# A graph network on one core: one more tile of every sixth ring is picked by TensorE, and the norms run in another order

### What does this kernel compute?

```python
def reference(x, src, dst, etype, ew, W, b, gamma, beta, weight, w_comp, bias):
    # layer 0: deg = edges per destination, norm = deg[src]^-1/2 * deg[dst]^-1/2
    y = relu(segment_sum((x @ W)[src] * norm, dst) + b)
    x = layernorm(x + gamma * (y - mean(y)) * rsqrt(var(y) + eps) + beta)
    # layer 1
    coef = w_comp[etype]                              # edges x 8
    msg = sum(x[src] @ weight[k] * coef[:, k] for k in range(8)) * ew
    return layernorm(x + relu(segment_sum(msg, dst) + bias))
```

### What does the change do?

In every sixth ring (4, 10, 16 and 22) tile 13 is no longer gathered but picked by TensorE, with a one-hot buffer of its own (`oh_extra`) and a place in `G_odd` that no gather uses. The last ring's extra tile goes the same way. In the norms, the single last block comes first (`BACK`), the 25 blocks share five reciprocals and shifts instead of seven, the last four blocks are made by VectorE, and the batch norm's scale and shift are computed by a shorter chain, ahead of the split of the picks' indices.

```diff
+    EXTRA_AT = 4
+    BACK = (QH - 1,) + tuple(range(QH - 1))
+    LAST_OF = (0, 2, 4, 5, 6)
+    AHEAD = {3: 0, 4: 1, 6: 2}
...
     # GpSimd: which tiles a ring leaves out
-                                    ROW_TILE if u % GANG == GANG - 1 else RING)
+                                    (ROW_TILE,) if u % GANG == GANG - 1 else (EXTRA,) if u + 1 == EXTRA_AT else ())
...
     # TensorE
+            def extra_pick(w, e, ring):
+                pe.wait_ge(s_ohextra, w * EXTRAS + (e + 1))
+                pe.wait_ge(s_picked, (w * RINGS + ring) * 2 + 3)
+                for h in range(HB):
+                    last = t.matmul(misc[0][:, 0:3 * D], oh_extra[:, h, :],
+                                    Xparts[:, h, :, :].rearrange("p c f -> p (c f)"),
+                                    start=(h == 0), stop=(h == HB - 1))
+                last.then_inc(s_extra, 1)
...
                         if u < GANG - 1 or not before_last:
                             pe.wait_ge(s_S, (w * RINGS + i) * 2 + 6)
                             coefs(w * RINGS + i + 2)
                         through_bases(w, i, i, whole, 0)
+                        if m == EXTRA_AT - 1:
+                            extra_pick(w, two, i + 1)
...
     # VectorE
+            def extra_out(w, e):
+                dve.wait_ge(s_extra, w * EXTRAS + (e + 1))
+                v.tensor_reduce(G_extra, misc[0][:, 0:3 * D].rearrange("p (c f) -> p f c", c=3),
+                                AX_X, ALU.add).then_inc(s_extraout, 1)
...
+                        coefficients(w, i + 1, 0)
+                        picked_out(w, i + 1, 0)
+                        one_hot_of_sources(w, i + 2, 0)
+                        if m == EXTRA_AT:
+                            one_hot_of_extra(w, i + 1)
+                        coefficients(w, i + 1, 1)
+                        picked_out(w, i + 1, 1)
+                        one_hot_of_sources(w, i + 2, 1)
+                        weigh(w, i + 2)
+                        if m == EXTRA_AT:
+                            extra_out(w, two)
+                        add_tiles(w, i, i, range(RING), 0)
...
     # VectorE, the end of the row norm
+                reciprocal_and_shift(3)
+                reciprocal_and_shift(4)
+                dve.wait_ge(s_fshift, (layer + 1) * len(LAST_OF))
+                for h in range(HB - 5, HB - 1):
+                    v.tensor_scalar(to[:, h, :], Y[:, h, :], rstd[:, h:h + 1], shift[:, h:h + 1],
+                                    ALU.mult, ALU.add).then_inc(made, 1)
```

More of the change, by code:

```diff
@@ L86, in gnn_kernel @@
     STRIDE = -(-PAIRS // 4) * 4
-    assert HB == 4 * (QH - 1) + 1
+    assert HB == 4 * (QH - 1) + 1 and QH == 7
     assert NQ == 4 and RINGS * RING == TILES and (TILES - RING + PICKS[1] + 1) * P <= E
@@ L93, in gnn_kernel @@
     assert ACT_CHUNKS == (NQ + 1) * GANG and GANGS % 4 == 0
+    EXTRAS = GANGS // 2 + 1
+    assert EXTRA_AT % 2 == 0 and EXTRA_AT % GANG == 1
     assert HALF < EXTRA < PICKS[1] and EXTRA != ROW_TILE
@@ L190, in gnn_kernel @@
         G_odd = sb("G_odd", [P, RING, D], F32)
-        G_rows = [sb(f"G_rows{i}", [P, D], F32) for i in range(2)]
+        G_extra = G_odd[:, PICKS[0], :]
+        oh_extra = sb("oh_extra", [P, HB, P], BF16)
+        G_rows = [sb("G_rows0", [P, D], F32), G_odd[:, PICKS[1], :]]
         unit = sb("unit", [P, P], BF16)
@@ L233, in gnn_kernel @@
         bn_scale = sb("bn_scale", [P, 1], F32)
+        bn_inv = sb("bn_inv", [P, 1], F32)
         bn_shift = sb("bn_shift", [P, 1], F32)
@@ L281, in gnn_kernel @@
         s_x1 = sem("s_x1")
+        s_x1v = sem("s_x1v")
+        s_outrv = sem("s_outrv")
         s_x1b = sem("s_x1b")
@@ L344, in gnn_kernel, with quads_of, blocks_of @@
         halves = (slice(0, (HB + 1) // 2), slice((HB + 1) // 2, HB))
+        def quads_of(g_of):
+            return BACK[LAST_OF[g_of - 1] + 1 if g_of else 0:LAST_OF[g_of] + 1]
+        def blocks_of(g_of):
+            qs = quads_of(g_of)
+            return slice(4 * qs[0], min(4 * qs[-1] + 4, HB))
         def four(q):
@@ L413, in _ @@
                 e0 = ((RINGS - 1) * RING + EXTRA) * P
-                sp.dma_start(picks_i[RINGS + 1:RINGS + 2, n, :], src[e0:e0 + P].rearrange("(r x) -> r x", r=1)
+                sp.dma_start(picks_i[RINGS + EXTRAS:RINGS + EXTRAS + 1, n, :], src[e0:e0 + P].rearrange("(r x) -> r x", r=1)
                              ).then_inc(s_lpick, 16)
+                e0 = (EXTRA_AT * RING + EXTRA) * P
+                far = 2 * GANG * stride
+                last = e0 + (EXTRAS - 2) * far
+                sp.dma_start(picks_i[RINGS + 1:RINGS + EXTRAS - 1, n, :],
+                             src[e0:last].rearrange("(r x) -> r x", x=far)[:, 0:P]).then_inc(s_lpick, 16)
+                sp.dma_start(picks_i[RINGS + EXTRAS - 1:RINGS + EXTRAS, n, :],
+                             src[last:last + P].rearrange("(r x) -> r x", r=1)).then_inc(s_lpick, 16)
             e0 = (GANG * RING + ROW_TILE) * P
@@ L611, in normalise @@
             def normalise(layer, to, made):
-                for q in range(HB // 4):
-                    pool.wait_ge(s_fshift, layer * QH + q + 1)
-                    for h in range(4 * q + 2, 4 * q + 4):
+                for g_of in range(len(LAST_OF) - 1):
+                    pool.wait_ge(s_fshift, layer * len(LAST_OF) + g_of + 1)
+                    for h in (h for q in quads_of(g_of) if q < QH - 1 for h in range(4 * q + 2, 4 * q + 4)):
                         g.tensor_scalar(to[:, h, :], Y[:, h, :], rstd[:, h:h + 1], shift[:, h:h + 1],
@@ L758, in _ @@
             a.activation(bn_scale[:, :], bn_mv[:, 1:2], ACT.Sqrt, bias=eps_c[:, :]).then_inc(s_act, 1)
-            act.wait_ge(s_bn, 2)
-            for q in range(QH):
+            act.wait_ge(s_bn, 3)
+            for q in BACK:
                 hs, cols = four(q)
@@ L768, in picks_as_numbers, with root, rows @@
                 a.copy(unit[:, :], ident[:, :])
-                a.copy(picks[0:RINGS + 2, :, :, :], picks_hl[:, :, :, :]).then_inc(s_picks, 1)
+                a.copy(picks[0:RINGS + 1 + EXTRAS, :, :, :], picks_hl[:, :, :, :]).then_inc(s_picks, 1)
             def normalise(layer, to, made):
[L773 to L784, removed]
+                def root(g_of):
+                    hs = blocks_of(g_of)
+                    act.wait_ge(s_fev, layer * QH + LAST_OF[g_of] + 1)
+                    a.activation(rstd[:, hs], mv[:, hs, 1], ACT.Sqrt, bias=eps_c[:, :]).then_inc(s_froot, 1)
+                def rows(g_of, part=slice(None)):
+                    act.wait_ge(s_fshift, layer * len(LAST_OF) + g_of + 1)
+                    for h in (h for q in quads_of(g_of)[part] for h in range(4 * q, min(4 * q + 2, HB))):
+                        a.activation(to[:, h, :], Y[:, h, :], ACT.Identity, bias=shift[:, h:h + 1],
+                                     scale=rstd[:, h:h + 1]).then_inc(made, 1)
+                root(0)
+                if layer == 0:
+                    picks_as_numbers()
+                rows(0)
+                root(1)
+                rows(1)
+                root(2)
+                rows(2, slice(0, 1))
+                root(3)
+                rows(2, slice(1, 2))
+                root(4)
+                rows(3)
             normalise(0, Xs, s_x1)
@@ L980, in back @@
                 for q in range(QH):
-                    hs, cols = four(q)
+                    hs, cols = four(BACK[q])
                     n = layer * QH + q
@@ L996, in _, with sources @@
             pe.sem_inc(s_S, 2)
-            def sources(i, oh_done, extra=False):
+            def sources(i, oh_done, extra=()):
                 pe.wait_ge(s_ohpick, oh_done)
                 for part in range(2) if extra else ():
-                    t.matmul(misc[1][:, 2 * P:3 * P], unit[:, RINGS + 1:RINGS + 2].to_broadcast([P, P]),
+                    t.matmul(misc[1][:, 2 * P:3 * P], unit[:, bass.ds(RINGS + 1 + extra[0], 1)].to_broadcast([P, P]),
                              picks[:, part, 0, :], start=(part == 0), stop=(part == 1))
@@ L1035, in coefs, with tiles_of @@
                 last.then_inc(s_cmm, 1)
-            def tiles_of(w, i, odd, nth, quads, beside=False, plain=None, gang=None, buf=0, before_last=False,
-                         last_ring=False):
+            def extra_pick(w, e, ring):
[6 more added lines that the diff above has]
+                last.then_inc(s_extra, 1)
+            def tiles_of(w, i, odd, nth, quads, beside=False, plain=None, gang=None, buf=0, next_extra=(), extra=(),
+                         unpicked=0):
                 rows, landed = (G_odd, s_g_odd) if odd else (G, s_g)
@@ L1049, in tiles_of @@
                             pe.wait_ge(s_picked, (w * RINGS + i) * 2 + (PICKS.index(j) + 2))
-                        elif j == EXTRA and last_ring:
-                            pe.wait_ge(s_extraout, w + 1)
-                            source = G[:, j, :]
+                        elif j == EXTRA and extra:
```

(85 more changed lines are left out.)

52 lines of the change are left out of this document (33 added, 19 removed).

### What does the profiler show before the change?

How to read it: one execution, slowest core, us unless ns; L and a number is a source line. 1 busy time by engine, 2 the same in 40 slices (tenths; PEclk the granted TensorE clock), 3 DMA queues, 4 the chain that set the end, 5 groups by cost and what they waited for, 6 DMA issues and landing times.

```text
span 724.9 us, 20596 instructions
## 1 busy us (share of the span) xinstructions
PE 610.2 (84%) x5045; PEld 490.8 (68%) x5045; DVE 578.5 (80%) x1863; ACT 269.2 (37%) x626; POOL 505.7 (70%) x582
## 2 busy tenths in 40 slices
PE   2259999999996179998999999889899899999872
PEld 1239999999994156776777777667677667777752
DVE  8999999999958987778877877677777678777556
ACT  1657777777725741221122221122112111221114
POOL 2047777777787477777777777777777777777753
PEclk9559999999998579999999999999999999999985
DMA  6052222222220332222222232232222222222213
GB/s 171 3 178 72 79 76 77 79 77 76 80 54 0 90 81 67 72 70 70 69 72 70 68 77 73 58 76 77 68 70 68 71 68 71 69 71 67 69 28 89
DMA packets 37682, 52.98 MB, mean 73 GB/s; under 512 B 10565, under 2 KB 25558, under 8 KB 37606
## 3 DMA queue, kind: packets, MB, share of 16 engines
q0 software_dynamic: 17504, 35.88, 19.7%
q1 hardware_dynamic: 16352, 13.88, 6.2%
q10 hardware_dynamic: 3750, 2.44, 1.4%
HBM read 46.56 MB, written 5.60 MB: 72 GB/s over the span
## 4 chain that ended last, share of the span: by engine, by line
POOL 48%; DVE 24%; issue 21%; DVEq 2%; PE 2%; DMA 2%; ACT 1%; POOLq 1%; SPq 0%; ACTq 0%
POOL keys_room L631 23%; POOL G_odd L631 22%; DVE keys_room L1266 7%; DVE oh_src L1265 4%; POOL late L537 3%; DVE sum L1287 2%; DVE Y L1287 2%; DVE stats L1410 1%; DVEq L1287 1%; PE misc L1129 1%; DMA G_odd<-x_dram,idx 1%; DVE Y L1421 1%; DVE Y L1532 1%; DVE Xparts L1325 0%; DVE Xs L1316 0%
## 5 line engine op out<-in xcount | busy, mean ns | idle before, releaser
L1017 PE MATMUL misc<-Xparts,sum 128*128 128x384 bf16 x1300 | 232.3, 331 | 12.6 <-DVE keys_room L1437 12.6
L631 POOL DMA_INDIRECT keys_room<-x_dram,idx x178 | 170.4, 957 | 57.9 <-issue 57.6
L631 POOL DMA_INDIRECT G_odd<-x_dram,idx x177 | 167.0, 944 | 54.0 <-issue 54.0
L1428 DVE TENSOR_TENSOR sum<-misc,node_id 128x3200 bf16<-128x3200 f32 x53 | 184.6, 3483 | 10.4 <-PE misc L1005 9.8
L1017 PEld LDWEIGHTS misc<-Xparts,sum 128*128 128x128 bf16 x1300 | 128.5, 101 | 90.6 <-DVE keys_room L1437 16.2
L814 ACT COPY late<-ring_ps 128x384 f32<-128x384 f32 x104 | 49.7, 478 | 283.1 <-PE ring_ps L1064 268.5
L910 PE MATMUL z_ps<-room,Xparts 128*128 128x216 bf16 x1200 | 151.5, 258 | 1.5 <-DVE Y L1287 1.5
L537 POOL DMA_INDIRECT late<-xs_dram,idx x128 | 122.3, 956 | 40.0 <-issue 37.9
L729 ACT CAST room<-ring_ps 128x300 bf16<-128x300 f32 x288 | 114.1, 411 | 36.2 <-PE ring_ps L901 25.6
L910 PEld LDWEIGHTS z_ps<-room,Xparts 128*128 128x128 bf16 x1200 | 112.5, 98 | 11.6 <-DVE Y L1287 2.8
L1491 DVE TENSOR_TENSOR late<-late,z_ps 128x12 f32 x416 | 69.6, 167 | 52.2 <-DVE late L1491 1.2
(11 more groups left out here) (196 smaller groups left out, 545.3 us busy)
## 6 DMA issues: line engine op xcount, KB each, us to landing
G_rows<-x_dram SPq DMA_DIRECT2D x544, 0.5 KB
G_rows<-x_dram ACTq DMA_DIRECT2D x480, 0.5 KB
types<-in_edge_type_dram SPq DMA_DIRECT2D x28, 192.0 KB
keys_room<-x_dram,idx POOLq DMA_INDIRECT x178
G_odd<-x_dram,idx POOLq DMA_INDIRECT x177
late<-xs_dram,idx POOLq DMA_INDIRECT x128
types<-in_edge_type_dram SPq DMA_DIRECT2D x27, 64.0 KB
x_dram<-Xs SPq DMA_DIRECT2D x6, 256.0 KB
```

What stands on the lines that cost most here:

```text
L631: g.indirect_dma_start(rows[:, q, :], None, x1_dram[:, :], bass.IndirectOffsetOnAxis(ap=idx[:, 2 * odd + b, j:j + 1], axis=0)).then_inc(la ...
L1017: last = t.matmul(misc[0][:, 0:3 * D], oh_pick[:, n, h, :], Xparts[:, h, :, :].rearrange("p c f -> p (c f)"), start=(h == 0), stop=(h == H ...
L1428: v.tensor_tensor(oh_pick[:, n, :, :], misc[1][:, n * P:(n + 1) * P].unsqueeze(1).to_broadcast([P, HB, P]), node_id[:, :].unsqueeze(2).to_ ...
```

### What were the times without the change?

| what | value |
|---|---|
| median of 3 runs | 727.58 us (726.79 to 728.32) |
| the profiled execution | 726.76 us, span 724.9 us |
| TensorE busy | 610.2 us, 84% of the span |
| VectorE busy | 578.5 us, 80% |
| GpSimd busy | 505.7 us, 70% |
| ScalarE busy | 269.2 us, 37% |
| chain that ended last | GpSimd 48%, VectorE 24%, issue 21% |
| mean granted TensorE clock | 0.937 of full |

### What was predicted before the run?

Gathers were taken to pace the rings by 10 us; picks at +25 us use that up, leaving +15, less 1 for the last ring and 4 for the norms: +10 us, so 738 us, range 729 to 744.

### Faster or slower?

| | before | after |
|---|---|---|
| median | 727.18 us (725.12 to 729.32, 6 runs) | 758.8 us (757.23 to 760.28, 6 runs) |
| span of the profiled execution | 724.9 us | 755.4 us |

A forecast was written before the change was run, and what follows sets the result against it.

The forecast's parts named there:

- Gathers set the pace: In the rings, GpSimd's gathers were taken to set the pace, only 10 us ahead of TensorE and VectorE over 21 rings.
- The gathers that the change saves: On GpSimd, four gathers fewer were to save about 5 us, worth nothing once the 10 us are used up.
- The price of a pick: On the hand-over between TensorE and VectorE, each extra pick was to cost 6.3 us, four of them 25 us.
- Three terms of the sum: Within a pick's 6.3 us: comparison delaying the second coefficients about 2.5 us, bases 2.85 us, and 0.2 us at the end.
- the 25 matmuls: On TensorE, each extra pick was to add 25 matmuls of 0.179 us, 4.5 us, before VectorE's reduce.
- the cadence of a ring: For the hand-over of TensorE and VectorE, one ring was taken as 16.30 us, so 21 rings as 342.3 us.
- The last ring: In the last ring, the pick comes earlier and waits for no gather: -1 us.
- The norms: In the row norms, new block order, fewer reciprocals, four blocks on VectorE and a shorter batch chain: -4 us.

### Why the direction was right and the size far off

**Main cause, measured.** The four extra picks lie on the hand-over of rings between TensorE and VectorE. Taken out of the changed kernel alone, they bring it from 758.8 to 729.87 us, 28.9 of the 31.6 us. But they cost that much only together with a second thing: VectorE's new loop over six rings, at whose end it stalls, 3.16 us of idle time each time. With the loop written out and the picks kept the kernel took 739.0 us, and with the loop written out and no picks 729.9. So the picks cost 9 us in straight code and 29 us in the loop, and the loop costs nothing without picks and 20 us with them. Before the change, gathers paced the rings and waits for gathers hid whatever the hand-over of rings between TensorE and VectorE lost; the picks used up that slack, and from then on every stall of the two engines counted in full. The traces bear this out: rings 1 to 24 took 400.3 us (written out) and 402.2 us (six-ring loop) without picks, with waits for gathers in both, and 409.8 and 430.4 us with them, with none.

**Gathers set the pace, with about 10 us of slack.** The prediction had GpSimd's gathers 10 us ahead as the slower side. Right, and it decided the sign. The kernel before took 401.2 us for rings 1 to 24 where 24 rings at 16.30 us are 391.2. Without the picks three kernels with three forms of the loop all took 729.8 to 729.9 us. The gathers that the change saves, 5 us of GpSimd, were worth nothing, as forecast: the changed kernel waits for no gather in rings 1 to 24.

**The price of a pick: 6.3 us forecast, 9.5 measured.** The mechanism was the forecast one: the comparison delays the second coefficients, and the matmuls stand between the bases and VectorE's additions. The additions began 4.3 us after the bases' start at 332.37 us in the kernel before, and in the changed kernel, at its first pick, 343.78 - 333.46 = 10.3 us after it:

```profile
336.69 4.65 DVE L1491 TENSOR_TENSOR late<-late,z_ps 128x12 f32 x16
```

Three terms of the sum were too small. TensorE was held up 3.0 us, not 2.5 (ring 3: 18.76 us against 15.75). After its 2.63 us of idle time its granted clock was 0.66 over 5 us, and the bases took 4.30 us, not 2.85 (4.53 at the other three picks). And the additions began 1.36 us after the reduce, not 0.2. These are 0.5 + 1.45 + 1.2 = 3.1 us; the 25 matmuls, at 4.23 us and not 4.5, take 0.3 off, and the ring behind each pick adds 0.35. With the comparison cut to one block of 25 (the same matmuls behind it) the kernel took 743.45 us: the bases were back at 2.85 us, ring 3 at 15.92, and ring 4 stayed at 20.30 us. So the comparison and the slower clock behind it are about half of the price, the matmuls and the reduce the rest. The Trainium skill, page "TensorE: Matmul & The Clock Gate", section "What's actually happening", names the two states of 1.2 and 2.4 GHz and says that the throttled one is the default, which activity releases; the traces agree as far as 2.85 us at clock 1.00 and 4.30 us in a stretch of 0.66. The clock is no fixed part of the price: with VectorE's loop written out TensorE idled 2.63 us at each of the four picks too, but the bases took 4.16 and 4.12 us behind two of them and 2.85 and 2.86 behind the others, where the granted clock was 1.00.

**The step that failed: the cadence of a ring was taken as 16.30 us throughout, and the loop's form as free.** The prediction did not price VectorE's loop going from one ring to six at all. Two things came of it. A plain ring now takes 15.75 us, 13.2 us less in 24 rings. And each end of the loop costs 4.4 to 4.7 us in its ring, 14.4 us in all with the rings just behind. In the sum of the changed kernel the two nearly cancel, but the loop's form does not cancel: written out, the kernel keeps the 15.75 us, loses the stall and takes 739.0 us, 19.8 less. Some 14 us of that are the stall and some 5 are cheaper pick rings. That the forecast of 738 us is, to 1 us, what the kernel takes with the loop written out is luck: the forecast had the picks, the last ring and the norms too cheap and the plain rings too long.

The stall is the jump back: with the loop written out ring 6 took 15.74 us and not 20.17, and in the changed kernel VectorE idled 0.04 us where the loop is entered and 0.27 where it is left, but 3.13 to 3.16 at each jump. What the engine waits for there is not shown. One explanation is that the code has to be fetched again. In the 3.4 us of the stall (380 to 383.4 us) two packets came on the queue for instructions:

```profile
q14 instruction: 2, 0.02, 1.6%
```

But three came in 372.0 to 375.4 us, where VectorE was busy. Over the whole execution the queue carried 74 packets with the six-ring loop, 67 with the loop written out and 57 with the one-ring loop. The Trainium skill, page "Runtime: NRT & Kernel Launch", section "Instruction fetch mechanics", says that code is prefetched in sequence only, and that a jump to a target outside the pages held forces a fetch before execution goes on. The counts agree with that as far as the six-ring loop fetched the most, though written out the code is longer; that the fetch is the stall they do not show. At the jump of the loop over one ring VectorE idled 0.61 us. That a shorter body (two or three rings) would jump without the stall was not tried.

**The last ring: -1 us forecast, +3.5 measured.** Its pick was moved ahead of its first tiles. The forecast counted the waits for gathers that vanish, and not that VectorE now waits 6.02 us for the pick's matmuls before it adds ring 24, which TensorE needs before it can go on (4.74 us idle, then bases at 3.73 us instead of 1.92). Put back where it stood, the pick gave 3.5 us back (729.8 to 726.27 us).

**The norms: -4 us forecast, 0 measured.** The new order and the fewer reciprocals were to give about 2 us in each of two places. At the end the last layer norm is 1.2 to 1.6 us shorter in the traces. In the middle the last block of rows was ready 1.4 us earlier (246.10 against 247.47 us), of which 0.5 was there before the batch norm's chain, but the first gather then took 4.34 us and not 1.94, and the second began at 254.19 us and not 253.25. With hardly more than the norms changed the kernel took 726.27 us beside 726.42. How much of the end's gain a gather-paced kernel keeps is below what the medians resolve.

Sum of the changed kernel: picks +38.2, ends of the loop +14.4, faster plain rings -13.2, waits for gathers that vanish -10.0, last ring +3.1, norms -1.8: +30.7 us, beside 30.5 measured between the spans. The forecast sum of +10 us had picks at +25, nothing for the loop's ends and nothing for faster rings, the last ring at -1 and the norms at -4.

### What carries over to other kernels?

When one engine paces a loop and two others hand work to and fro just behind it, write down the slack of the pair over a whole round (10 us in 24 rings here) before giving it work: once the slack is used, all that it hid comes due, old stalls too. An item put on the pair costs what it adds to the chain of waits and not its busy time: 4.0 us on VectorE and 4.2 us on TensorE became 9.5 us a time. And a loop body that grows sixfold so that one ring in six can differ is a change of its own: measure it alone, and also beside the straight code, in the regime where it will run.

### What did the runs show of the hardware?

- VectorE idled 3.13 to 3.16 us at the jump back of a loop over six rings and 0.61 us at that of a loop over one; written out, ring 6 had no such idle time. The loop's form cost 0 us of kernel time where gathers paced it and 20 us, some 14 of them this stall, where they did not.
- 2.63 us of idle time on TensorE were followed by bases of 4.30 to 4.54 us instead of 2.85 at four picks of four in the changed kernel, and at two of four (4.16 and 4.12 us) with VectorE's loop written out. At the other two the granted clock stayed at 1.00.
- The additions, whose destinations VectorE loads into registers, began 1.36 us after a reduce that had waited (1.11 us with the loop written out), with nothing in the profile to wait for; in plain rings they follow the multiplication before them at once. That the loads are the reason was not tried.
- The first gather after the stores of the rows took 4.34 us instead of 1.94 in the changed kernel, whose norms store the rows in another order, and 4.33 to 4.35 us in all six kernels made from it; what makes it so long was not tried.
